# Mamba block with gated residual and an eight-expert FFN on one core: FFN steps two states earlier, the routing weight inside the product of gate and up, y gated in its PSUM bank, the last two turns together

**Trace summary.** The page is one execution under the profiler, slowest core; times in us unless marked ns, Lnnn a source line. Parts: engine busy times, 40 slices in busy tenths (PEclk is TensorE's granted clock), DMA queues, the critical chain, the costliest instruction groups (busy, mean ns, idle before and its releaser), DMA issues.

```text
span 210.9 us, 2737 instructions
## 1 busy us (share of the span) xinstructions
PE 170.0 (81%) x914; PEld 143.3 (68%) x914; DVE 154.5 (73%) x246; ACT 119.0 (56%) x240; POOL 145.4 (69%) x127
## 2 busy tenths in 40 slices
PE   8779985951538289996795999778869998989994
PEld 8648954841537278875694888567758877878883
DVE  0785987969692999299989955998999397457410
ACT  4376399997431573856736639476554873053330
POOL 0267919979999998979899699789997942100000
PEclk9996999597555558999998599999979999999999
DMA  5906995992710523040403800000010000010001
GB/s 166 295 30 250 411 424 210 359 418 56 300 64 0 200 51 148 17 185 0 200 0 120 326 5 0 2 0 3 0 50 0 2 0 3 0 50 3 0 0 50
DMA packets 6797, 23.18 MB, mean 110 GB/s; under 512 B 1144, under 2 KB 4096, under 8 KB 4736
## 3 DMA queue, kind: packets, MB, share of 16 engines
q1 hardware_dynamic: 5168, 21.69, 27.0%
q10 hardware_dynamic: 1616, 1.33, 2.0%
HBM read 21.84 MB, written 1.18 MB: 109 GB/s over the span
## 4 chain that ended last, share of the span: by engine, by line
POOL 37%; PE 23%; DVE 16%; issue 11%; ACT 10%; DMA 2%; POOLq 0%; SPq 0%; DVEq 0%
POOL dbu L341 17%; POOL ch L351 8%; POOL raw_gs L378 6%; PE wb L1000 5%; DVE conv_h L627 4%; PE wb L854 4%; DVE hps L627 3%; POOL wlo L356 2%; DMA conv_h<-in_conv_w_t 2%; ACT dab L455 2%; POOL du L363 2%; POOL x_sb L368 2%; PE yb L1000 2%; DVE fnm L688 1%; PE yb L893 1%
## 5 line engine op out<-in xcount | busy, mean ns | idle before, releaser
L341 POOL TENSOR_TENSOR dbu<-du,b_rows 128x512 f32<-128x512 f32 x62 | 78.2, 1279 | 6.9 <-DMA b_rows<-bc_hbm 6.6
L455 ACT ACTIVATE dab<-delta,a_neg 128x255 f32<-128x255 f32 x128 | 54.9, 467 | 42.9 <-DVE conv_h L627 26.2
L627 DVE TENSOR_TENSOR_SCAN hps<-dab,dbu 128x512 f32<-128x512 f32 x38 | 46.5, 1224 | 9.3 <-ACT dab L455 5.9
L893 PE MATMUL yb<-consts_sb,ch 128*128 128x128 f32 x256 | 43.5, 312 | 10.2 <-POOL ch L351 6.2
L893 PEld LDWEIGHTS yb<-consts_sb,ch 128*128 128x128 f32 x256 | 36.4, 163 | 17.1 <-POOL ch L351 7.7
L351 POOL TENSOR_TENSOR ch<-conv_h,c_rows 128x512 f32<-128x512 f32 x24 | 30.7, 1277 | 13.8 <-DVE conv_h L627 13.7
L627 DVE TENSOR_TENSOR_SCAN conv_h<-dab,dbu 128x512 f32<-128x512 f32 x26 | 31.6, 1216 | 1.0 <-POOL dbu L341 0.6
L648 DVE TENSOR_TENSOR ch<-hps,c_rows 128x512 f32<-128x512 f32 x38 | 26.3, 692 | 1.3
L1000 PE MATMUL wb<-down_sb,raw_gs 128*128 128x256 f32 x112 | 26.4, 380 | 0.6 <-DVE raw_gs L748 0.6
L945 PE MATMUL wb<-whi,ctx_hi 128*128 128x512 f32 x56 | 25.9, 463 | 0.0
L947 PE MATMUL wb<-whi,ctx_lo 128*128 128x512 f32 x56 | 23.7, 423 | 0.0
(11 more groups left out here) (142 smaller groups left out, 254.5 us busy)
## 6 DMA issues: line engine op xcount, KB each, us to landing
b_rows<-bc_hbm SPq DMA_DIRECT2D x7, 1024.0 KB, 5.1
c_rows<-bc_hbm SPq DMA_DIRECT2D x7, 1024.0 KB, 6.1
raw_gs<-in_w_gate_up SPq DMA_DIRECT2D x1, 2048.0 KB, 11.7
x_sb<-in_x ACTq DMA_DIRECT2D x1, 1024.0 KB, 8.4
down_sb<-in_w_down SPq DMA_DIRECT2D x1, 1024.0 KB, 16.9
out<-x_sb SPq DMA_DIRECT2D x3, 256.0 KB, 2.2
conv_h<-in_conv_w_t SPq DMA_DIRECT2D x1, 512.0 KB, 4.7
b_rows<-bc_hbm SPq DMA_DIRECT2D x1, 512.0 KB, 6.4
```

The costliest lines, as they stand in the source:

```text
L341: gp.tensor_tensor(halves(dbu[:, g % RING, :]), du[:, b % 2, :, :], row_of(b_rows, b, n), ALU.mult)\
L455: last = act.activation(dst[:, c, 1:L], delta[:, b, c, 1:L], ACT.Exp, scale=a_neg[:, c, n:n + 1])
L627: dve.tensor_tensor_scan(dst, dab[g % DA][:, :], dbu[:, g % RING, :], 0.0, ALU.mult, ALU.add)\
L893: return pe.matmul(yb[:, o:o + P], src[:, c, t * P:(t + 1) * P], ident, start=False, stop=stop, is_transpose=True)
```

**Timings so far.**

- time, median of 3 runs: 213.72 us (212.55 to 214.35)
- the profiled execution: 212.74 us, span 210.9 us, granted TensorE clock 0.877
- busy: TensorE, VectorE, GpSimd, ScalarE: 170.0, 154.5, 145.4, 119.0 us
- chain that ended last, by engine: GpSimd 37%, TensorE 23%, VectorE 16%, issue 11%, ScalarE 10%
- 125 to 160 us, of 35.00: TensorE, VectorE, ScalarE, GpSimd: 28.77, 29.91, 23.08, 30.66 us
- 180 to 211 us, of 31.00: TensorE, VectorE, ScalarE, GpSimd: 27.57, 12.88, 8.22, 0.70 us

**Task.**

```python
# B = 4 sequences of L = 256 rows, x of width 256, ctx of width 128, 16 states, 8 experts, 2 per row
def ssm(h, z):                                        # the attention-like part, a selective scan
    u = silu(causal_conv4(in_proj(h)) + conv_b)       # 256 channels
    dt_lo, Bm, Cm = split(x_proj(u)); delta = softplus(dt_proj(dt_lo) + dt_proj_b)
    state[e,n] = state * exp(delta * A[e,n]) + delta * u * Bm[n]      # over t
    y = sum_n state[e,n] * Cm[n] + D * u
    return swap(y * silu(z))
def ffn(x):
    scores = x @ router_w
    w, idx = top_k(softmax(scores), 2); w = w / sum(w)
    act = silu(x_e @ gate_proj[e]) * (x_e @ up_proj[e])
    return sum_e w[e] * (act @ down_proj[e])
x = x + tanh(g_xattn) * ssm(ctx, layernorm(x))
x = x + tanh(g_ffn) * ffn(layernorm(x))
```

**Modification.** The products of c and h go to VectorE for 7 states instead of 9, 9 and 8 in the bodies 1 to 3 (GpSimd gets the others). The multiplication by tanh(g) and silu(z) writes into the bank yb itself, and VectorE, not GpSimd, adds it to x right behind; it stands after state 0 instead of 2, with the row statistics behind it. The product of the negated mean and the inverse deviation goes from VectorE to GpSimd. The weighing on GpSimd is gone: VectorE makes gate x weight x up expert by expert, four instructions of 128 columns for one of 512. All FFN steps of TensorE, ScalarE and VectorE come two states earlier, the last down products in states 14 and 1 instead of 2 and 3 of the next body; the turns of states 14 and 15 both follow state 0 of the next body. Ranks and unnormalised weights are kept in the scores' PSUM bank, which is given back later, after the weights. Warm-up matmuls ahead of the tail are 16 instead of 8. silu(z) has a buffer of its own and no longer waits for x1.

```diff
--- before.py
+++ after.py
@@ -41,15 +41,15 @@
     QE = 512 // F
     HALVES = NE // QE
     NQ = TC * HALVES
-    FCHAIN = 11
-    FVAR = 5
+    FCHAIN = 13
+    FVAR = 6
     ON_DVE = [
         [0, 1, 2, 3, 4, 6, 7, 8, 9, 10, 12, 13, 14, 15],
-        [1, 3, 5, 7, 9, 11, 13, 14, 15],
-        [1, 3, 5, 7, 9, 11, 13, 14, 15],
-        [1, 3, 5, 7, 9, 11, 13, 15],
+        [1, 3, 5, 8, 10, 13, 15],
+        [1, 3, 5, 8, 10, 13, 15],
+        [1, 3, 5, 8, 10, 13, 15],
     ]
     def on_dve(b, n):
...
@@ -363,19 +360,11 @@
                 gp.tensor_tensor(flat(du[:, b % 2, :, :]), flat(delta[:, b, :, :]), flat(u[:, b, :, :]), ALU.mult)\
                   .then_inc(du_ready, 1)
-            def add_residual(b):
-                gp.wait_ge(yg_ready, b + 1)
-                gp.tensor_tensor(flat(x_sb[:, b, :, :]), flat(yg), flat(x_sb[:, b, :, :]), ALU.add).then_inc(x1_ready, 1)
             def inv_std(b):
                 gp.wait_ge(fchain, FCHAIN * b + FVAR)
                 gp.tensor_tensor(frs[:, :], fve[:, :], minus_half.to_broadcast([P, TC]), ALU.pow).then_inc(frs_ready, 1)
-            def weigh(b, q):
-                if q == 0:
-                    gp.wait_ge(w_ready, b + 1)
-                gp.wait_ge(w_read[bank_of(f"g{q}", b)], nth(f"g{q}", b) + 1)
-                gp.tensor_tensor(by_expert(gs, q), by_expert(gs, q), weights_of(q), ALU.mult).then_inc(gw_ready, 1)
+                gp.wait_ge(frs_ready, b + 1)
+                gp.tensor_tensor(fnm[:, :], fneg[:, :], frs[:, :], ALU.mult).then_inc(fnm_ready, 1)
             def body(b):
                 ffn, proj = b > 0, b + 1 < B
@@ -384,16 +373,12 @@
                         state_input(b, n + LEAD)
                     elif proj:
                         state_input(b + 1, n + LEAD - NS)
+                    if ffn and n == 1:
+                        inv_std(b - 1)
                     if not on_dve(b, n):
                         c_times_h(b, n)
-                    if ffn and n == 2:
-                        add_residual(b - 1)
-                    if ffn and n == 3:
-                        inv_std(b - 1)
                     if not ffn and 5 <= n < 5 + PIECES:
                         low_weights(n - 5)
-                    if ffn and 9 <= n < 9 + NQ:
-                        weigh(b - 1, n - 9)
                     if proj and n == 11:
                         take_du(b + 1)
@@ -459,8 +444,6 @@
                 if b == 0:
                     act.wait_ge(zn_ready, 1)
                     act.wait_ge(ld_x, 16)
-                else:
-                    act.wait_ge(x1_ready, b)
                 for c in range(EC):
                     last = act.activation(sz[:, c, :], x_sb[:, b, c, :], ACT.Silu,
                                           bias=znm[:, b, c:c + 1], scale=zrs[:, b, c:c + 1])
@@ -469,7 +452,8 @@
             def z_turned(b):
                 k = bank_of("zt", b)
                 act.wait_ge(w_full[k], nth("zt", b) + 1)
-                act.wait_ge(yg_ready, b)
+                if b > 0:
+                    act.wait_ge(yg_ready, b)
                 act.activation(flat(szt[:, :, :]), wb[k][:, :], ACT.Copy).then_inc(w_read[k], 1)
             def high_weights(k):
@@ -531,22 +515,21 @@
                         high_weights(n - 3)
                     if not ffn and n == 9:
                         z_turned(0)
-                    if b >= 2 and n == 0:
-                        hidden_out(b - 2, 3)
-                        z_turned(b - 1)
-                    if ffn and n == 4:
+                    if ffn and n == 2:
                         normalise(b - 1)
+                    if ffn and n == 3:
+                        xn_high(b - 1)
                     if ffn and n == 5:
-                        xn_high(b - 1)
-                    if ffn and n == 7:
                         router_exp(b - 1)
                         act.preload_act_table_set(SILU_SET)
                         for q in range(NQ):
                             gate_silu(b - 1, q)
                         z_silu(b)
                         act.preload_act_table_set(EXP_SET)
-                    if ffn and n >= 13:
-                        hidden_out(b - 1, n - 13)
+                    if ffn and 11 <= n < 11 + NQ:
+                        hidden_out(b - 1, n - 11)
+                    if ffn and n == 15:
+                        z_turned(b)
             act.preload_act_table_set(EXP_SET)
             act.wait_ge(ld_col, 16)
...
@@ -663,14 +644,15 @@
                 dve.sem_inc(w_read[k], 1)
             def gate_y(b):
                 dve.wait_ge(turned, NS * (b + 1))
                 dve.wait_ge(w_read[bank_of("zt", b)], nth("zt", b) + 1)
                 if b == 0:
                     dve.wait_ge(tanh_ready, 1)
-                else:
-                    dve.wait_ge(x1_ready, b)
-                dve.scalar_tensor_tensor(flat(yg), yb[:, :], tg[:, 0:1], flat(szt), ALU.mult, ALU.mult)\
+                dve.scalar_tensor_tensor(yb[:, :], yb[:, :], tg[:, 0:1], flat(szt), ALU.mult, ALU.mult)\
                    .then_inc(yg_ready, 1)
+                dve.wait_ge(yg_ready, b + 1)
+                dve.tensor_tensor(flat(x_sb[:, b, :, :]), yb[:, :], flat(x_sb[:, b, :, :]), ALU.add).then_inc(x1_ready, 1)
             def row_stats(b):
                 k = FCHAIN * b
@@ -682,10 +664,7 @@
                     dve.bn_aggr(fmv[:, t, :], fst[:, t, :]).then_inc(fchain, 1)
                 dve.wait_ge(fchain, k + 2 * TC)
                 dve.tensor_scalar(fve[:, :], fmv[:, :, 1], EPS, None, ALU.add).then_inc(fchain, 1)
-            def row_shift(b):
-                dve.wait_ge(frs_ready, b + 1)
-                dve.scalar_tensor_tensor(fnm[:, :], fmv[:, :, 0], -1.0, frs[:, :], ALU.mult, ALU.mult).then_inc(fnm_ready, 1)
+                dve.tensor_scalar(fneg[:, :], fmv[:, :, 0], -1.0, None, ALU.mult).then_inc(fchain, 1)
             def xn_low(b):
                 k = bank_of("xnt", b)
...
@@ -723,38 +707,47 @@
                 dve.tensor_tensor(flags, flags, order.unsqueeze(1).to_broadcast([P, TC, 2 * NE * NE]), ALU.mult)\
                    .then_inc(fchain, 1)
                 dve.wait_ge(fchain, k + 2)
-                dve.tensor_reduce(rank[:, :, :], beats.rearrange("p t e h r -> p t e (h r)"),
-                                  mybir.AxisListType.X, ALU.add).then_inc(done, 1)
-            def router_weights(b, done, count):
-                k = FCHAIN * b + FVAR + 3
+                dve.tensor_reduce(small_in(src, 0), beats.rearrange("p t e h r -> p t e (h r)"),
+                                  mybir.AxisListType.X, ALU.add).then_inc(fchain, 1)
+            def router_weights(b, src, done):
+                k = FCHAIN * b + FVAR + 4
+                rank, ew = small_in(src, 0), small_in(src, 1)
                 dve.wait_ge(esc_ready, b + 1)
-                dve.wait_ge(done, count)
-                dve.scalar_tensor_tensor(ew[:, :, :].rearrange("p t e -> p (t e)"), rank[:, :, :].rearrange("p t e -> p (t e)"),
+                dve.wait_ge(fchain, k)
+                dve.scalar_tensor_tensor(ew.rearrange("p t e -> p (t e)"), rank.rearrange("p t e -> p (t e)"),
                                          2.0, esc[:, :, :].rearrange("p t e -> p (t e)"), ALU.is_lt, ALU.mult)\
                    .then_inc(fchain, 1)
                 dve.wait_ge(fchain, k + 1)
-                dve.tensor_reduce(tsum[:, :], ew[:, :, :], mybir.AxisListType.X, ALU.add).then_inc(fchain, 1)
+                dve.tensor_reduce(tsum[:, :], ew, mybir.AxisListType.X, ALU.add).then_inc(fchain, 1)
                 dve.wait_ge(fchain, k + 2)
                 dve.reciprocal(trec[:, :], tsum[:, :]).then_inc(fchain, 1)
                 dve.wait_ge(fchain, k + 3)
-                dve.tensor_tensor(wt[:, :, :], ew[:, :, :], trec[:, :].unsqueeze(2).to_broadcast([P, TC, NE]), ALU.mult)\
+                dve.tensor_tensor(wt[:, :, :], ew, trec[:, :].unsqueeze(2).to_broadcast([P, TC, NE]), ALU.mult)\
                    .then_inc(w_ready, 1)
+                dve.wait_ge(w_ready, b + 1)
+                dve.sem_inc(done, 1)
+            def weighed(src, q):
+                t, half = q // HALVES, q % HALVES
+                for e in range(QE):
+                    cols_e = slice(e * F, (e + 1) * F)
+                    ex = half * QE + e
+                    last = dve.scalar_tensor_tensor(gs[:, q, cols_e], gs[:, q, cols_e], wt[:, t, ex:ex + 1],
+                                                    src[:, cols_e], ALU.mult, ALU.mult)
+                return last
             def hidden(b, q):
-                k = bank_of(f"u{q}", b)
-                dve.wait_ge(gw_ready, NQ * b + q + 1)
+                k, kg = bank_of(f"u{q}", b), bank_of(f"g{q}", b)
+                dve.wait_ge(w_read[kg], nth(f"g{q}", b) + 1)
                 dve.wait_ge(w_full[k], nth(f"u{q}", b) + 1)
-                dve.tensor_tensor(gs[:, q, :], wb[k][:, :], gs[:, q, :], ALU.mult).then_inc(w_read[k], 1)
-            def weigh_direct(b, q):
```

(93 more changed lines are left out.)

**Effect.** New time over old: 1.026, so slower.

The kernel after took 218.82 us (median of 4, 217.91 to 219.07), against 213.55 us (212.55 to 214.35) for the kernel before: 1.026 times as long, 95% interval 1.022 to 1.030. The profiled execution took 219.07 us, span 217.3 us, at a granted TensorE clock of 0.866 (before 212.74, 210.9 and 0.877). The forecast was 209.3 us.

The account below looks back on a forecast made before the run. The prediction took the state loop, with VectorE and GpSimd both nearly full and waiting in turns, to set the pace in bodies 1 to 3; 213.7 - 2 (end) - 3 x 0.8 (bodies) = 209.3 us, 8 in 10 between 205.5 and 213.8.

Parts of the forecast that it names:

- the sum: Whole kernel: 213.7 us, less 2 us at the end, less 3 x 0.8 us for bodies 1 to 3, gives 209.3 us.
- GpSimd loses some 3 us a body, and little of it reaches the end: Bodies 1 to 3: GpSimd's load falls some 3 us each, but it then mostly waits for scans.
- VectorE stays near its old load: Bodies 1 to 3: fewer c and h products and no row shift offset small products, about 4 us more, and x1 additions.
- So each body gets 0.3 to 1 us shorter, 2.4 us in the sum: Bodies 1 to 3: VectorE's changed work and a removed 0.71 us wait save 0.3 to 1 us each, summed as 3 x 0.8.
- the other side: Bodies: VectorE waits 2 us at y's gating, GpSimd behind it, small products take 300 ns; 217 us; slower by over 1%: 0.12.
- VectorE's wait for the up product from TensorE stays at 8.9 us: State loop: VectorE's largest single wait, 8.9 us in total, stays because the FFN steps keep their distance in states.
- At the end TensorE has most of its work done two states earlier: 2 us: Last gating of y, idle 3.02 us behind TensorE: hidden turns and down products mostly done by then, 2 us less.
- In the tail cheaper weighing brings nothing: Tail: TensorE is dense there, so cheaper weighing gains nothing.

**Why the prediction was wrong.**

The forecast was 209.3 us (205.5 to 213.8) and faster; the kernel took 218.82 us against 213.55.

**The main cause is where the steps were put.** The gating of y (the product with tanh(g) and silu(z)) now stands behind the first scan of the next body, and at three of the four gatings TensorE has the down products of quarter 2 ahead of the last turns that the gating needs. VectorE waits 1.96, 2.76, 4.03 and 3.51 us there, 12.3 us in all, against 3.0 us before. (The first of them has no down products in the way; TensorE's turns waited there for GpSimd's last piece of the low weights.) With those down products moved behind the turns, and 8 warm-up matmuls in place of 16, the kernel took 215.36 us. The warm-ups have no part in that: from the last gating to the end it was 30.05 us against 30.02. With all steps back after their old states it took 216.05 us, and, the scores' bank given back early as well, 212.85 us (before, on the same chip: 213.72), with all other parts of the change still in it. The price of the places alone shows with the bank given back early in both: 216.50 us at the new places, 212.85 us at the old ones.

**The second cause is the late release of the scores' bank**, which the forecast left out of the sum altogether. Ranks and unnormalised weights moved into that PSUM bank, so it is given back behind one more scan and the weights, and the gates of quarter 1 wait for it. Giving it back early brought the changed kernel from 218.82 to 216.50 us (ratio 1.026 to 1.018), and the one with the old places from 216.05 to 212.85 us. At the new places a part of this gain came with a higher granted clock of TensorE (0.92 against 0.88 between the second and the last gating), and the two are not separated.

Point by point:

- *GpSimd loses some 3 us a body, and little of it reaches the end.* Right: it was 8.4 us less busy, and its wait for scans rose from 13.7 to 25.8 us.
- *VectorE stays near its old load.* Right: 154.5 and 154.0 us, though the forecast left out the negated mean (0.45 us on average), which VectorE makes in place of the row shift. Four products of 128 columns took 1.10 to 1.12 us together where the estimate was 1.0. The Trainium skill, "VectorE: DVE Perf Modes", section "The TRN2 errata — SBUF-src ops pay a fixed extra latency per instruction", gives (N+151)/0.96 ns for an fp32 tensor_tensor. The trace agrees at 512 columns (691 ns for the addition of x1, one of its inputs in PSUM). At 128 columns that would be an estimated 291 ns, near the 299 ns of the router's comparison before. The four products in a row, another instruction, came to 275 to 280 ns each.
- *So each body gets 0.3 to 1 us shorter, 2.4 us in the sum.* This is the step that failed most. It counted VectorE's work and one wait and put the gating's waits inside the bodies at nothing; they stood only in the other side. The first three gatings, which had waited for nothing, waited 8.75 us. The wait for GpSimd's addition, 5.6 us, did go, but VectorE then came earlier to the gating, which the turns end. The last gating started at 187.28 us in place of 181.0: 6.3 us later, where the sum had it 4.4 us earlier.
- *VectorE's wait for the up product from TensorE stays at 8.9 us.* It was 11.4 us in the bodies. The distance in states was indeed kept, but the bank that the gates need came back later. With the bank given back early and nothing else changed these waits fell from 3.77, 3.63 and 3.98 us to 3.20, 2.84 and 2.62 us.
- *At the end TensorE has most of its work done two states earlier: 2 us.* This failed too. The last gating waited 3.51 us, against 3.02, so the term of -2 us came out at +0.5. The timeline of the kernel after ahead of it:

```profile
182.01 1.27 POOL L348 TENSOR_TENSOR ch<-conv_h,c_rows 128x512 f32<-128x512 f32 x1 [1.71 <-DVE conv_h L608]
...
183.08 0.69 DVE L629 TENSOR_TENSOR ch<-hps,c_rows 128x512 f32<-128x512 f32 x1
...
184.04 1.89 PE L984 MATMUL wb<-down_sb,raw_gs 128*128 128x256 f32 x8
...
185.77 1.47 PE L877 MATMUL yb<-consts_sb,ch 128*128 128x128 f32 x12
...
187.28 0.76 DVE L652 SCALAR_TENSOR_TENSOR yb<-yb,tg,szt 128x512 f32<-128x512 f32 x1 [3.51 <-PE yb L877]
```

GpSimd's product of state 14 was ready at 183.3 us and VectorE's of state 15 at 183.8, but TensorE went into the down products of quarter 2 (184.04 us), which the change had moved from behind the turns to ahead of them, and reached the turns at 185.77 us. The diff of TensorE's program shows this order; the forecast read "two states earlier" as "done earlier". The FFN's own chain, from gating to hidden product, took 69.9 us over three where it had taken 71.8, and its first gating started 2.0 us earlier, for two states fewer ahead of it.

- *In the tail cheaper weighing brings nothing.* Right: 29.9 us from the last gating to the end before, 30.0 us after.

- *The other side: VectorE waits 2 us at the gating, 217 us.* The place was right and the size near (waits of 1.96 to 4.03 us, 218.82 us). GpSimd's product for the last turn but one, which it names, did not end the last three of these waits: it was ready 0.5, 1.8 and 2.5 us before TensorE turned to it. It comes next, though: with the down products out of the way TensorE stood 0.68 us for it at the third gating. With the old lists, which give VectorE five products more, state 14 of two bodies among them, the kernel took 220.42 us. This way deserved far more than a chance of 0.12.

The Trainium skill, "Perfetto Trace Analysis", section "Tensor Engine Instruction (MATMUL, LD_WEIGHTS)", says that TensorE's queue reorders only to a limited degree (it can pull weight loads ahead of running matmuls), and that those of VectorE, ScalarE and GpSimd keep strict order. The traces agree: the twelve turns start as the eight down products end, though their inputs lay ready, and VectorE starts no scan while the gating waits.

What stays open: with the down products behind the turns, giving the bank back early as well changed nothing (1.010 both times, with intervals of 0.3 to 0.6% to either side), although it brought 2.3 and 3.2 us elsewhere. Two things are seen beside it, and neither is shown to be the cause. With both edits VectorE was 2.5 us busier than with the down products moved alone; a part of that is the multiplication that makes the routing weights, 0.9 us in each body with its inputs back in SBUF against 0.17 us. And TensorE's granted clock between the second and the last gating was 0.88 with both edits, 0.92 with the early release alone; no run separates the clock from the waits. And with both edits the new places are still 1.4% slower than the old places with the early release; that this comes from the gating behind the first scan is only argued, from its wait of 9.7 us against 3.3, since moving it alone wasn't tried.

**What to carry to other kernels.**

When steps are shifted on several in-order engines, write down for each wait what now stands ahead of its last producer in that engine's queue; an equal shift of all steps is not neutral for a step that joins two loops, as the gating joins the states and the FFN. Put short steps that another engine waits for ahead of long ones that nobody waits for yet, and look at when each buffer is given back: giving back early a bank that held a few small values was worth 1.6 to 3.2 us here, except where the order of the turns had been mended first.

**What I had not expected of the hardware.**

Four VectorE products of 128 columns, with one operand in PSUM and a scalar for each partition, took 1.10 to 1.12 us together, where the pair that they stand for, weighing and product of 512 columns, took 0.69 us each on VectorE in the tail before: the small form is cheaper than the pair, and dearer only than the single product. Split over two engines, with GpSimd weighing, the pair was slower than the small form by 1.6 us (214.45 against 212.85 us) with the steps at their old states, and 1.2 us faster (217.65 against 218.82 us, within the intervals) at the new ones.

A VectorE multiplication of only 128x16 values took 0.17 us with one input in PSUM and 0.88 to 0.90 us in the bodies with both in SBUF (the changed kernel with the bank given back early), each time beside a GpSimd product of 1.3 us. With the steps at their old states and the bank given back early it took 0.18 us in most of its four places and 0.81 us once. So small values are not cheap wherever they lie: here the bank saved VectorE 0.7 us in each body, and still cost more by being given back late.
